# A macaron block on eight cores: a shorter warm-up, two moved steps at the start, and a last FFN worked tile by tile

## The chip, the cores and the metric

The kernel runs on the 8 cores of one Trainium2 chip, all at once, each on its own share of the batch; the cores exchange nothing. The metric is the device time of one execution in microseconds, which is that of the slowest core.

## The reference

x has shape (32, 512, 256), float32. Three residual steps follow each other, each on the layer norm of the running x: an FFN with half weight, attention, the same FFN again.

```python
def ffn(x, W_r, W_k, W_v, mu_r, mu_k):
    x_prev = concatenate([zeros(B, 1, C), x[:, :-1, :]], axis=1)
    xr = mu_r * x + (1 - mu_r) * x_prev
    xk = mu_k * x + (1 - mu_k) * x_prev
    r = sigmoid(xr @ W_r.T)
    k_act = square(relu(xk @ W_k.T))
    return r * (k_act @ W_v.T)

x = x + 0.5 * ffn(layernorm(x), ...)
x = x + attention(layernorm(x), Wq, Wk, Wv, Wo, bo)   # scores of each position over the 16 heads' sums
x = x + 0.5 * ffn(layernorm(x), ...)
```

## The kernel before, in words

Each core has four batch items of 512 positions, held in SBUF as res0 to res3: 128 partitions, four tiles of positions, 256 channels. Eight FFN passes are numbered q = 0 to 7 (the first FFN of items 0 to 3, then the second FFN of items 0 to 3), and attention of an item lies between its two passes. Products run in fp32r with each operand split into a high part and a low part: ScalarE makes the high one (a copy that rounds), VectorE or GpSimd (POOL) subtracts it from the original to get the low one. `k_high`, `r_high`, `v_high` are the products with the high part of the activation, `k_low`, `r_low`, `v_low` those with its low part.

The order of the work is written out by hand for every engine: each engine's block ends in a long list of calls, and an engine works its list strictly in order, waiting on semaphores where a call needs another engine's result. SyncE (SP) issues nearly all loads and all stores, also in a written order: the first half of item 0, a wait until that has landed, the weight w_fk, item 1, w_fr, w_fv, item 2 and so on; at the end it stores each item's parts, item after item, waiting ahead of each part for the add that made it.

The start: TensorE multiplies a blank tile 29 times (`warm(29)`, L498), then waits for the identity and turns the normalised item 0 (`turn_f(0, ·)`, L311), warms eight times more and starts the first FFN's k products (`k_high(0, 0)`, L319). Ahead of the turns come VectorE's statistics and moments (L699 to L707), POOL's root (`rstd`, `shift`, L883 to L889), and the normalisation of item 0, three tiles on VectorE (L718) and the fourth on ScalarE (L544). Behind the turns ScalarE scales by mu (`scale`, L573), VectorE adds the shifted part (`mix_prev`, L742), and ScalarE rounds (`mix_high`, L582). ScalarE also splits the weights (`split_high`, L533): w_fk ahead of its normalisation, w_fr between the scaling and the rounding.

The end, q = 7: `v_high` and `v_low` (L334, L342) write tokens by channels into ps_c, two tiles at a time; ScalarE has made the gate with a tanh (L609); VectorE forms (gate + 1) times the product (`apply_gate`, L752), and adds it to res (`add_ffn`, L276); SP stores (L302). PARTS gives the pieces in which a pass is gated, added and stored: halves, but for q = 7 the first half and then tiles 2 and 3. ADD_BY names the engine of each add: of q = 6 VectorE adds the first half and POOL the second. Two tiles share one of PSUM's banks in ps_a to ps_d.

## Time and profile before

| what | us |
|---|---|
| device time, median of the timed runs | 150.69 |
| device time of the profiled execution | 150.84 |
| span of its slowest core (core 5) | 149.3 |
| spans of the eight cores | 147.5 to 149.3 |
| TensorE busy on core 5 | 141.6 (95%) |
| VectorE, ScalarE, POOL busy | 120.1, 100.7, 65.7 |

The span of a core is the time from its first to its last instruction; the device time of the same execution is 1.5 us longer than the longest span. Engines in the rows: PE is TensorE's products, PEld its weight loads, DVE VectorE, ACT ScalarE, POOL GpSimd, SPq the DMA issues of SyncE. A blank product shows as two records. All times within a core are counted from its first instruction.

### The profile page before, as it was taken

To read this page: it belongs to the slowest core of one execution; us is meant where nothing else is said; L and a number is where in the kernel's file an instruction comes from. 1 tells how busy PE (TensorE), PEld (TensorE's weight loads), DVE (VectorE), ACT (ScalarE), POOL (GpSimd) and SP (SyncE) were. 2 spreads that over 40 slices of the span, in tenths; PEclk is the share of its full clock that TensorE was granted. 3 is DMA by queue.
4 is the path that set the end of the run, shared out by engine and by line. 5 is a ranking of instruction groups with operands and counts; after the bars stand their busy time and mean duration, and the time that the engine had idled before them with its cause. 6 is when DMAs were issued, how large, how long until landed. Compare 5 with 4: busy or idle time off the path is not lost.

```text
span 149.3 us, 3628 instructions; the slowest of 8 cores (147.5 to 149.3 us)
## 1 busy us (share of the span) xinstructions
PE 141.6 (95%) x1038; PEld 133.1 (89%) x1038; DVE 120.1 (80%) x277; ACT 100.7 (67%) x172; POOL 65.7 (44%) x61
## 2 busy tenths in 40 slices
PE   6995999999999999999999999999999999999990
PEld 6995698899989999979999988999988999889990
DVE  0448999997975969997988989798887799888673
ACT  2137999998986994206993068693597967799520
POOL 1052779556395560973219537900073613700040
PEclk9999999999999999999999999999999999999999
DMA  2489940000000000000000000000000000017015
GB/s 61 110 217 289 306 151 2 0 0 4 0 2 4 0 2 0 2 4 0 4 0 0 0 2 4 0 0 0 4 2 0 0 7 0 0 34 250 2 70 211
DMA packets 5969, 6.52 MB, mean 44 GB/s; under 512 B 576, under 2 KB 5056, under 8 KB 5952
## 3 DMA queue, kind: packets, MB, share of 16 engines
q1 hardware_dynamic: 5392, 5.97, 13.3%
q10 hardware_dynamic: 560, 0.33, 0.8%
q8 instruction: 9, 0.15, 0.4%
q14 instruction: 8, 0.07, 0.1%
HBM read 4.20 MB, written 2.10 MB: 42 GB/s over the span
## 4 chain that ended last, share of the span: by engine, by line
PE 84%; DMA 7%; issue 3%; ACT 1%; DVE 1%; SPq 1%; DVEq 0%; ACTq 0%
PE ps_c L334 12%; PE ps_a L334 11%; PE ps_d L348 8%; PE ps_d L409 7%; PE ps_c L342 7%; PE ps_a L342 6%; PE ps_c L319 5%; PE ps_b L311 4%; DMA w_fr<-in_f_wr 4%; PE ps_b L334 4%; PE ps_b L319 3%; DMA res<-in_x 3%; PE ps_a L475 3%; PE ps_b L342 3%; PE ps_c L325 2%
## 5 line engine op out<-in xcount | busy, mean ns | idle before, releaser
L276 POOL TENSOR_TENSOR res<-res,gate 128x512 f32<-128x512 f32 x5 | 7.1, 1419 | 21.0 <-DVE gate L752 21.0
L699 DVE BATCH_NORM_STATS2 stats<-res 128x6 f32<-128x256 f32 x32 | 11.6, 413 | 5.8 <-DMA res<-in_x 5.6
L883 POOL TENSOR_SCALAR neg_mean<-mean_var 128x4 f32<-128x4 f32 x8 | 1.8, 228 | 27.4 <-DVE mean_var L705 27.4
L498 PE MATMUL ps_d<-blank 128*128 128x128 f32 x74 | 11.0, 321 | 1.4 <-POOL blank L891 1.4
L498 PEld LDWEIGHTS ps_d<-blank 128*128 128x128 f32 x74 | 10.8, 236 | 1.4 <-issue 1.4
L238 POOL TENSOR_TENSOR mix0r_l<-mix0r,mix0r_h 128x1024 fp32r<-128x1024 f32 x4 | 10.0, 2510 | 3.6 <-ACT mix0r_h L582 3.6
L537 ACT ACTIVATE z_f<-res,shift,rstd 128x256 f32<-128x256 f32 x20 | 10.7, 598 | 0.8 <-POOL shift L889 0.8
L409 PE MATMUL ps_d<-z_a 128*128 128x256 f32 (+1 forms) x64 | 11.3, 329 | 0.0
L409 PEld LDWEIGHTS ps_d<-z_a 128*128 128x128 f32 x64 | 10.0, 191 | 1.2 <-issue 0.3
L268 POOL TENSOR_TENSOR res<-res,bo_all 128x1024 f32<-128x1024 f32 x4 | 9.5, 2386 | 2.9 <-ACT z_a L537 2.9
L245 DVE TENSOR_TENSOR act_l<-act_k,act_h 128x1024 fp32r<-128x1024 f32 x8 | 9.7, 1216 | 1.1 <-ACT act_k L600 1.1
L238 POOL TENSOR_TENSOR mix1r_l<-mix1r,mix1r_h 128x1024 fp32r<-128x1024 f32 x3 | 8.0, 2653 | 4.7 <-ACT mix1r_h L582 4.7
L276 DVE TENSOR_TENSOR res<-res,gate 128x512 f32<-128x512 f32 (+1 forms) x12 | 9.5, 824 | 0.2
L597 ACT ACTIVATE act_h<-act_k 128x1024 fp32r<-128x1024 f32 x8 | 8.5, 1062 | 0.1
L600 ACT ACTIVATE act_k<-act_k 128x1024 f32<-128x1024 f32 x8 | 8.5, 1066 | 0.0
L642 ACT ACTIVATE prob<-ps_d,low 128x16 f32<-128x16 f32 x4 | 1.1, 274 | 11.0 <-DVE low L790 11.0
L885 POOL TENSOR_TENSOR rstd<-var,minus_half 128x4 f32<-128x4 f32 x8 | 8.3, 1037 | 0.2
L334 PE MATMUL ps_c<-w_fv_h,act_h 128*128 128x256 f32 x32 | 8.2, 288 | 0.0
L334 PE MATMUL ps_c<-w_fv_l,act_h 128*128 128x256 f32 x32 | 8.0, 283 | 0.0
L609 ACT ACTIVATE gate<-ps_a 128x1024 f32<-128x1024 f32 x5 | 5.1, 1022 | 3.5 <-PE ps_a L342 3.5
L238 POOL TENSOR_TENSOR mix1k_l<-mix1k,mix1k_h 128x1024 fp32r<-128x1024 f32 x3 | 7.2, 2401 | 0.0
L311 PE MATMUL ps_b<-constants,z_f 128*128 128x128 f32 x48 | 6.8, 275 | 0.1
(221 smaller groups left out, 507.9 us busy)
## 6 DMA issues: line engine op xcount, KB each, us to landing
res<-in_x SPq DMA_DIRECT2D x7, 256.0 KB, 7.9
out<-res SPq DMA_DIRECT2D x7, 256.0 KB, 2.7
res<-in_x ACTq DMA_DIRECT2D x1, 256.0 KB, 5.0
w_fk<-in_f_wk SPq DMA_DIRECT2D x1, 256.0 KB, 2.9
w_fr<-in_f_wr SPq DMA_DIRECT2D x1, 256.0 KB, 6.1
w_fv<-in_f_wv SPq DMA_DIRECT2D x1, 256.0 KB, 6.7
w_k<-in_wk SPq DMA_DIRECT2D x1, 256.0 KB, 8.5
wq_d<-in_wq SPq DMA_DIRECT2D x1, 256.0 KB, 7.6
```

The lines of the kernel that those rows point to most:

```text
L238: eng.tensor_tensor(mix_l[s][j][:, :, :], mix[s][j][:, :, :], mix_h[s][j][:, :, :].bitcast(F32), ALU.subtract).then_inc(mixed_l[j][MIX_LOW ...
L245: eng.tensor_tensor(act_l[s][:, :, :], act_k[s][:, :, :], act_h[s][:, :, :].bitcast(F32), ALU.subtract).then_inc(act_l_made[ACT_LOW_BY[q]] ...
L276: eng.tensor_tensor(stream, stream, gate[q % 2][:, part, :], ALU.add).then_inc(added[ADD_BY[2 * q + h]].sem, 1)
L311: done = pe.transpose(ps[:, c * S + t * P:c * S + (t + 1) * P], z[:, t, c * P:(c + 1) * P], ident)
L319: pe.matmul(chan(ps)[:, d, :], wp[:, c, d * P:(d + 1) * P], src_h[:, c, :], start=(c == 0 and k == 0), stop=False, skip_group_check=True)
L334: pe.matmul(tok(ps)[:, t, :], src_h[:, c, t * P:(t + 1) * P], wp[:, c, :], start=(t % 2 == 0 and c == 0 and k == 0), stop=False, skip_grou ...
L342: done = pe.matmul(tok(ps)[:, t, :], src_l[:, c, t * P:(t + 1) * P], w_h[:, c, :], start=False, stop=(c == N - 1), skip_group_check=True)
L348: done = pe.matmul(out, lhs, rhs, start=(start and i == 0), stop=(stop and i == len(terms) - 1), skip_group_check=True)
L409: done = pe.matmul(out, za[:, columns.start:columns.start + P], za[:, columns], start=(t == 0 and columns.start == 0), stop=(t == T - 1), ...
L498: pe.matmul(ps_d[:, 0:P], blank[:, :], blank[:, :], start=True, stop=True)
L537: act.activation(z[:, t, :], res[b][:, t, :], ACT.Identity, scale=rstd[n, b][:, t:t + 1], bias=shift[n, b][:, t:t + 1]).then_inc(made.sem, 1)
L699: dve.bn_stats(stats_of[n, b][:, t, :], res[b][:, t, :]).then_inc(stat[n].sem, 1)
```

## The change

Four edits:

- the warm-up ahead of the turns has 21 blank products in place of 29;
- ScalarE's list begins with its part of the normalisation of item 0, and then splits w_fk; it was the other way round;
- VectorE does each of the first two `mix_prev` ahead of one half of item 1's statistics, in place of both behind them;
- the last FFN pass, q = 7, goes by single tiles: TensorE finishes high and low part of a tile before the next, odd tiles in ps_d in place of ps_c; the gate is made in halves; four gates, four adds and four stores. ScalarE copies res3 into the PSUM tensor that q = 6 has left, and the four last adds, all on VectorE, take it from there. Both adds of q = 6 are POOL's, which first waits for the low part of q = 7's activation.

```diff
-ADD_BY = [..., "dve", "pool", "dve", "dve", "dve"]
+ADD_BY = [..., "pool", "pool", "dve", "dve", "dve", "dve"]
-    PARTS = [HALVES] * (2 * B - 1) + [[HALVES[0], slice(T - 2, T - 1), slice(T - 1, T)]]
+    PARTS = [HALVES] * (2 * B - 1) + [[slice(t, t + 1) for t in range(T)]]
+        kept_made = signal("kept_made")
+        LAST = 2 * B - 1
+        def value(q, tiles):
+            alone = q == LAST and tiles.start % 2 == 1
+            return tok(ps_d if alone else PSUM["v", q][0])[:, tiles, :]
...
             def v_high(q, h):
...
-                tokens_high(ps, WH["fv"], WL["fv"], act_h[q % 2], TILES[h])
+                if q < LAST:
+                    tokens_high(ps, WH["fv"], WL["fv"], act_h[q % 2], TILES[h])
+                    return
+                tile = act_h[q % 2][:, :, h * P:(h + 1) * P]
+                product(value(q, PARTS[q][h])[:, 0, :], [(tile[:, c, :], w[:, c, :]) for c in range(N) for w in (WH["fv"], WL["fv"])],
+                        stop=False)
             def v_low(q, h):
                 pe.wait_ge(*shared_at(act_l_made, ACT_LOW_BY, q))
-                tokens_low(PSUM["v", q][0], WH["fv"], act_l[q % 2], [HALVES[h]], v_done)
+                if q < LAST:
+                    tokens_low(PSUM["v", q][0], WH["fv"], act_l[q % 2], [HALVES[h]], v_done)
+                    return
+                tile = act_l[q % 2][:, :, h * P:(h + 1) * P]
+                product(value(q, PARTS[q][h])[:, 0, :], [(tile[:, c, :], WH["fv"][:, c, :]) for c in range(N)],
+                        start=False).then_inc(v_done.sem, 1)
...
-            warm(29)
+            warm(21)
...
-            v_low(7, 1)
+            v_low(7, 1); v_high(7, 2); v_low(7, 2); v_high(7, 3); v_low(7, 3)
...
-            def make_gate(q):
+            def make_gate(q, h=None):
...
-                act.activation(gate[q % 2][:, :, :], tok(ps), ACT.Tanh, scale=0.5).then_inc(gate_made.sem, 1)
+                act.activation(gate[q % 2][:, half, :], tok(ps)[:, half, :], ACT.Tanh, scale=0.5).then_inc(gate_made.sem, 1)
+            def keep_last(h):
+                act.wait_ge(*gated.at(LAST - 1, h + 1))
+                ps = PSUM["v", LAST - 1][0]
+                act.activation(tok(ps)[:, HALVES[h], :], res[B - 1][:, HALVES[h], :], ACT.Copy).then_inc(kept_made.sem, 1)
...
-            split_high("fk"); normalize_first(); scale(0, "k", 0); scale(0, "k", 1); split_high("fr")
+            normalize_first(); split_high("fk"); scale(0, "k", 0); scale(0, "k", 1); split_high("fr")
...
-            mix_high(7, "r", 1); square_high(7); make_gate(6); square(7); make_gate(7)
+            mix_high(7, "r", 1); square_high(7); make_gate(6); square(7); keep_last(0)
+            make_gate(7, 0); make_gate(7, 1); keep_last(1)
...
             def apply_gate(q, h):
-                dve.wait_ge(*gate_made.at(q))
-                dve.wait_ge(*v_done.at(q, min(h, 1) + 1))
+                dve.wait_ge(*gate_made.at(q, h // 2 + 1 if q == LAST else 1))
+                dve.wait_ge(*v_done.at(q, h + 1))
...
+            def add_last(h):
+                tiles = PARTS[LAST][h]
+                dve.wait_ge(*gated.at(LAST, h + 1))
+                dve.wait_ge(*kept_made.at(h // 2))
+                ps = PSUM["v", LAST - 1][0]
+                dve.tensor_tensor(res[B - 1][:, tiles, :], gate[LAST % 2][:, tiles, :], tok(ps)[:, tiles, :],
+                                  ALU.add).then_inc(added["dve"].sem, 1)
...
-            stats("1", 0, 0); stats("1", 0, 1); moments("1", 0); normalize_first(); one_less_mu(); stats("1", 1, 0)
-            stats("1", 1, 1); mix_prev(0, "k", 0); mix_prev(0, "k", 1); moments("1", 1); mix_low(dve, 0, "k")
+            stats("1", 0, 0); stats("1", 0, 1); moments("1", 0); normalize_first(); one_less_mu(); mix_prev(0, "k", 0)
+            stats("1", 1, 0); mix_prev(0, "k", 1); stats("1", 1, 1); moments("1", 1); mix_low(dve, 0, "k")
...
-            act_low(dve, 7); apply_gate(6, 1); add_ffn(dve, 6, 0); apply_gate(7, 0); add_ffn(dve, 7, 0)
-            apply_gate(7, 1); apply_gate(7, 2); add_ffn(dve, 7, 1); add_ffn(dve, 7, 2)
+            act_low(dve, 7); apply_gate(6, 1); apply_gate(7, 0); apply_gate(7, 1)
+            add_last(0); apply_gate(7, 2); add_last(1); apply_gate(7, 3); add_last(2); add_last(3)
...
-            mix_low(pool, 5, "r"); root("2", 3); mix_low(pool, 6, "r"); add_ffn(pool, 6, 1)
+            mix_low(pool, 5, "r"); root("2", 3); mix_low(pool, 6, "r")
+            pool.wait_ge(*shared_at(act_l_made, ACT_LOW_BY, 7))
+            add_ffn(pool, 6, 0); add_ffn(pool, 6, 1)
```

## Rows read from the trace of the kernel before

**Rows 1.** The page's first line: span of the slowest core, and of all cores.
```profile
span 149.3 us, 3628 instructions; the slowest of 8 cores (147.5 to 149.3 us)
```
**Rows 2.** Chain of waits, core 5, first 25 us: start, us, what.
```profile
7.13 6.11 DMA w_fr<-in_f_wr
...
13.86 0.62 ACT mix0k_h L582
```
**Rows 3.** Chain of waits, core 3, first 18 us.
```profile
1.41 8.39 PE ps_d L498 x58
```
**Rows 4.** Timeline of core 5, start: start, us, engine, line, operation; in brackets idle time before.
```profile
8.71 0.63 ACT L533 ACTIVATE w_fk_h<-w_fk 128x512 fp32r<-128x512 f32 x1 [4.57 <-DMA w_fk<-in_f_wk]
9.24 1.09 DVE L718 TENSOR_SCALAR z_f<-res,mean_var,rstd 128x256 f32<-128x256 f32 x3 [1.29 <-POOL rstd L885]
9.63 0.60 ACT L544 ACTIVATE z_f<-res,shift,rstd 128x256 f32<-128x256 f32 x1 [0.29 <-POOL shift L889]
...
10.28 1.13 PE L311 MATMUL ps_a<-constants,z_f 128*128 128x128 f32 x8
...
12.21 0.75 DVE L699 BATCH_NORM_STATS2 stats<-res 128x6 f32<-128x256 f32 x2 [0.40 <-DMA res<-in_x]
12.88 1.39 DVE L742 SCALAR_TENSOR_TENSOR mix0k<-ps_a,one_minus_mu,mix0k 128x511 f32<-128x511 f32 x2
```
**Rows 5.** Timeline of TensorE: first L319 and last L342, core 5, then core 3.
```profile
14.72 0.47 PE L319 MATMUL ps_b<-mix0k_h,w_fk_h 128*128 128x512 f32 x1 [1.53 <-ACT mix0k_h L582]
...
144.85 0.64 PE L342 MATMUL ps_c<-w_fv_h,act_l 128*128 128x256 f32 x4
...
12.94 0.47 PE L319 MATMUL ps_b<-mix0k_h,w_fk_h 128*128 128x512 f32 x1 [0.49 <-ACT mix0k_h L582]
...
143.11 0.64 PE L342 MATMUL ps_c<-w_fv_h,act_l 128*128 128x256 f32 x4
```
**Rows 6.** Windows, core 5: length, busy (records) by engine, clock, DMA share, GB/s.
```profile
1.40:4.00 2.60, 2.60 (x12) 2.60 (x13) 0.00 (x0) 1.34 (x2) 0.00 (x0) 1.00 0.51 119
...
6.00:8.00 2.00, 2.00 (x19) 2.00 (x18) 1.74 (x9) 0.00 (x0) 0.16 (x1) 1.00 0.47 124
```
**Rows 7.** Timeline of core 5, end: VectorE, ScalarE, POOL, SP's issues.
```profile
141.06 1.22 DVE L245 TENSOR_TENSOR act_l<-act_k,act_h 128x1024 fp32r<-128x1024 f32 x1
...
142.79 0.68 DVE L276 TENSOR_TENSOR res<-res,gate 128x512 f32<-128x512 f32 x1
...
142.82 1.02 ACT L609 ACTIVATE gate<-ps_a 128x1024 f32<-128x1024 f32 x1 [2.73 <-PE ps_a L342]
...
143.02 1.61 POOL L276 TENSOR_TENSOR res<-res,gate 128x512 f32<-128x512 f32 x1 [12.61 <-DVE gate L752]
...
145.59 0.75 DVE L752 SCALAR_TENSOR_TENSOR gate<-gate,ps_c 128x256 f32<-128x256 f32 x2
146.26 0.75 DVE L276 TENSOR_TENSOR res<-res,gate 128x256 f32<-128x256 f32 x2
...
146.75 0.34 SPq L302 DMA_DIRECT2D out<-res  x1
...
147.19 0.38 SPq L302 DMA_DIRECT2D out<-res  x1
```
**Rows 8.** Chain of waits, core 5, end.
```profile
144.05 0.96 PE ps_c L334 x8
```
**Rows 9.** Timeline of core 5, VectorE and then POOL, from 58.5 us.
```profile
59.36 0.69 DVE L834 TENSOR_TENSOR res<-ps_c,res 128x512 f32<-128x512 f32 x1
...
60.75 2.85 DVE L276 TENSOR_TENSOR res<-res,gate 128x512 f32<-128x512 f32 x1
...
59.41 1.29 POOL L276 TENSOR_TENSOR res<-res,gate 128x512 f32<-128x512 f32 x1 [4.68 <-DVE gate L752]
60.67 2.39 POOL L238 TENSOR_TENSOR mix1k_l<-mix1k,mix1k_h 128x1024 fp32r<-128x1024 f32 x1
```
**Rows 10.** Timeline of core 5, SP: third of three stores of 256 KB.
```profile
134.28 1.39 SPq L302 DMA_DIRECT2D out<-res  x1
```

More of the change, by code:

```diff
@@ L37 @@
 ACT_LOW_BY = ["dve", "dve", "dve", "dve", "dve", "dve", "dve", "dve"]
-ADD_BY = ["dve", "dve", "pool", "pool", "pool", "dve", "dve", "pool", "dve", "dve", "dve", "dve", "dve", "pool", "dve", "dve", "dve"]
+ADD_BY = ["dve", "dve", "pool", "pool", "pool", "dve", "dve", "pool", "dve", "dve", "dve", "dve", "pool", "pool", "dve", "dve", "dve", "dve"]
 BIAS_BY = ["pool", "pool", "pool", "pool"]
@@ L600, in square @@
                 act.activation(act_k[q % 2][:, :, :], act_k[q % 2][:, :, :], ACT.Square).then_inc(act_made.sem, 1)
-            def make_gate(q):
-                act.wait_ge(*r_done.at(q))
+            def make_gate(q, h=None):
+                half = slice(0, T) if h is None else HALVES[h]
+                act.wait_ge(*r_done.at(q, None if h is None else h + 1))
                 if q >= 2:
-                    for h in range(2):
-                        act.wait_ge(*shared_at(added, ADD_BY, 2 * (q - 2) + h))
+                    for k in range(2):
+                        act.wait_ge(*shared_at(added, ADD_BY, 2 * (q - 2) + k))
                 ps = PSUM["r", q][0]
-                act.activation(gate[q % 2][:, :, :], tok(ps), ACT.Tanh, scale=0.5).then_inc(gate_made.sem, 1)
+                act.activation(gate[q % 2][:, half, :], tok(ps)[:, half, :], ACT.Tanh, scale=0.5).then_inc(gate_made.sem, 1)
[3 more added lines that the diff above has]
+                act.activation(tok(ps)[:, HALVES[h], :], res[B - 1][:, HALVES[h], :], ACT.Copy).then_inc(kept_made.sem, 1)
             def gram_high(b):
@@ L747, in apply_gate @@
                 tiles = PARTS[q][h]
-                dve.wait_ge(*gate_made.at(q))
-                dve.wait_ge(*v_done.at(q, min(h, 1) + 1))
-                ps = PSUM["v", q][0]
+                dve.wait_ge(*gate_made.at(q, h // 2 + 1 if q == LAST else 1))
+                dve.wait_ge(*v_done.at(q, h + 1))
                 part = gate[q % 2][:, tiles, :]
-                dve.scalar_tensor_tensor(out=part, in0=part, scalar=1.0, in1=tok(ps)[:, tiles, :],
+                dve.scalar_tensor_tensor(out=part, in0=part, scalar=1.0, in1=value(q, tiles),
                                          op0=ALU.add, op1=ALU.mult).then_inc(gated.sem, 1)
```

## The prediction, made before the result was known

> **What bounds the kernel now.** I read the page's head first, then the chain of waits of the first 25 us on the slowest core, the same chain on another core, the timeline of both ends, and the windows of the warm-up.
>
> The slowest core, 5, spans 149.3 us [rows 1]; its execution took 150.84 us, 1.54 us more than the span, and the median of the timed runs is 150.69, 0.15 below it. TensorE is busy for 95% of the span. What the reader should see in [rows 5] is how little moves between the two ends: on core 5 the first product of the first FFN (L319) starts at 14.72 and the last product (L342) ends at 144.85 + 0.64 = 145.49, 130.77 later; on core 3 it is 12.94 and 143.75, 130.81. Whatever happens in between, the two cores need the same time for it, so the kernel has only two places where an edit like this one can act: what comes ahead of the first L319, and what comes behind the last L342. The change edits just these.
>
> The front. On core 5 the chain runs through loads, not through an engine [rows 2]: SP issues w_fr at 7.13, behind the first half of x, and it lands 6.11 later, at 13.24, ScalarE splits it, then makes mix0k_h at 13.86, and L319 follows at 14.72 with 1.53 us of TensorE idle before it [rows 5]. So first L319 = landing of w_fr + 1.48 us. On core 3 the chain is another one [rows 3]: there the warm-up products hold TensorE until 1.41 + 8.39 = 9.80, and the turns follow. Core 3 is 1.8 us ahead of core 5, and the slowest core sets the time.
>
> The end. After 145.49 core 5 gates two tiles (145.59), adds two (146.26 to 147.01) and SP issues their stores at 146.75 and 147.19 [rows 7]; the span ends 2.1 us after the last issue.
>
> **Warm-up of 21 in place of 29.** A product shows as two records. In the second window of [rows 6] 19 records fill 2.00 us, 0.105 each, so eight products fewer are 8 x 0.21 = 1.7 us of TensorE. On core 5 the turns follow the warm-up at 10.28 [rows 4]; it now ends near 8.6. The first normalised tile is there at about 9.24 + 0.4 = 9.6, ScalarE's tile 3 at 9.63 + 0.60 = 10.23 and VectorE's third at 10.33 [rows 4]. The turns start at 9.7 in place of 10.28, wait for these two, and are done about 0.3 us earlier. None of it reaches L319, which waits for w_fr. Value on core 5: nothing; the work that hides it is the 1.53 us in which TensorE already waits.
>
> **ScalarE normalises ahead of its first weight split.** On core 5 the split of w_fk (8.71, 0.63) ends before POOL's shift releases the normalisation at 9.63 [rows 4]: the tile comes no earlier, and the split moves behind it, to 10.2 to 10.8. Behind it in ScalarE's queue stands the scaling of mix0k, which waits for the turns and so starts about when the split ends; POOL's low part of w_fk, for which I take the 1.29 us of an operation of the same size [rows 9], is ready by 12.2, before L319. Value: nothing, on a core whose w_fk lands late up to one split of 0.63 us.
>
> **VectorE mixes ahead of the next statistics.** Two statistics take 0.75 us, and one pair waited 0.40 us for its load; the two mixes took 1.39 from 12.88 [rows 4]. With the first mix behind a scaling of half the tensor, about 11.5 in place of 12.88, mix0k is complete by about 13.5; but mix0k_h stands behind the split of w_fr in ScalarE's queue and still starts at 13.86 [rows 2]. The moved statistics then end near 14.2 and VectorE is free again before its next step, the low part of mix0k, at 15.1. Value on core 5: nothing. On a core where w_fr is early it is worth something, but there the time isn't set.
>
> **Last FFN by tiles.** TensorE issues the same 24 products in the same total: eight take 0.96 us [rows 8], so a tile of six takes 0.72, and the last still ends at 145.49. The low parts are wanted behind the first four products instead of the first eight, at about 143.1, and VectorE has them at 141.06 + 1.22 = 142.28 [rows 7]. The four gates become free to follow tile by tile: with the lag of before (145.59 - 145.49 = 0.10) tile 2 is gated at 144.87, tile 3 at 145.59. A 128x256 step takes 0.42 us and its successor starts 0.33 later, two in 0.75 [rows 7]. So: gate of tile 2 at 144.87, add of tile 1 at 145.20, gate of tile 3 at 145.59, add of tile 2 at 145.93, add of tile 3 at 146.26, done at 146.68, where before it was 147.01. One step, 0.33 us, has left the end.
>
> The adds now take res from PSUM, where ScalarE put it, while POOL does both adds of FFN 6. That this lets the two run side by side is seen in [rows 9]: beside POOL's add at 59.41 (1.29 us) VectorE's add out of PSUM at 59.36 takes 0.69, while an add with both operands in SBUF, started at 60.75 beside POOL's next operation, takes 2.85: it ends when POOL does. ScalarE's first copy lies in the 2.73 us that it idled before its last gate [rows 7], the second behind the two half gates that replace the 1.02 us one, ready by about 144.5 where the add of tile 2 wants it at 145.93; without that cover each is one more half-size step of ScalarE, about 0.6 us, ahead of an add.
>
> SP's queue decides whether the 0.33 us arrive. POOL starts behind the last low part, at 142.28 and a lag of some 0.1; two adds, the second 1.26 behind the first as 60.67 is behind 59.41 [rows 9], end at 144.97, so the second store of batch 2 goes at 145.05. Behind it in order stand tiles 0 to 3. One issue follows another after 147.19 - 146.75 = 0.44 us: 145.49, 145.93, 146.42 (its add ends at 146.35), 146.86. The last is issued 0.33 before 147.19. There is no more than 0.05 us of slack in that row. Bounds: POOL's add took 1.61 in this very place before [rows 7]; two of these make it 145.68, 146.12, 146.56, 147.00, 147.44, which is 0.25 later than before. I take 1.29, since the 1.61 stood beside VectorE's SBUF add of 142.79 that is now gone [rows 7]. And one issue can be held: the third of three 256 KB stores within 1.2 us took 1.39 us instead of 0.38 [rows 10]. Now 768 KB, one store of 256 KB and four of 128, are issued within 1.8 us. The third there had two whole stores in front of it; here at most one and two halves are, and the first of these is partly gone, so I take no hold and keep it for the range.
>
> **Sum** against the profiled time: 150.84 + 0 (front) - 0.33 (end) = 150.51; with the 0.15 between it and the median, 150.36, say 150.4.
>
> **The warm clock.** In [rows 6] the first 2.60 us hold 12 records, 0.22 each, the later 2.00 us hold 19, 0.105 each, though the granted clock reads 1.00 in both: TensorE starts at the pace of its lower level, 1.2 GHz, and reaches that of 2.4 GHz while the warm-up runs. After 1.53 us of idle time on core 5 and after 0.49 us on core 3 the first L319 takes the same 0.47 us [rows 5]: the level held. With 21 products TensorE idles first about 1.1 us ahead of the turns and, the extra eight products being over 0.3 us sooner, about 1.85 us ahead of L319. Between 1.53 and 1.85 us no row tells whether the level holds; I take that it does, as the nearest row says.
> The Trainium skill, "TensorE: Matmul & The Clock Gate", in "What's actually happening", states that the half clock is the default, that activity releases it, and that an idle stretch brings it back. By that rule a shorter warm-up with longer gaps could put the first FFN at half speed, and the sum would be that of the clock rival below in place of 150.4; the trace agrees with its first half (0.22 us a record, then 0.105), and shows no return.
>
> **The rivals.**
> Stores line up (slower than before). The place is SP's queue behind POOL's second add. It decides from the point where that add ends later than about 145.0, or where the third of the small stores is held. Price by the bounds above: 147.44 in place of 147.19, +0.25, so 150.9; with a hold of 1.0 on one issue up to 151.6. For it: no slack, five issues in a row. Against: POOL's cover is proved in [rows 9].
> The front pays. If the slowest core of the timed runs is one of core 3's kind, whose warm-up holds the turns, then the turns start as much earlier as on core 5, 10.28 - 9.7 = 0.6 us, and the time is 150.69 - 0.33 - 0.6 = 149.8. For it: three of the four edits aim there. Against: the slowest core of the profile waits for a load, and cores of core 3's kind are 1.8 us ahead.
> The clock falls before the first FFN. TensorE would run at half pace as long as at the start; [rows 6] show the low pace for at least 2.6 us, and the high one by 6.0, 4.6 us after its start. Half of that is lost: 1.3 to 2.3 us, so 151.7 to 152.7. Against: the 1.53 us that did no harm.
>
> **How the numbers follow.** Forecast (front hidden, one step of the end gone): 0.54. Stores line up: 0.25. The front pays: 0.15. The clock: 0.06. The forecast alone lies between 150.1 and 150.7. The range reaches down to 149.6, past the front's 149.8, and up to 151.2, which holds the store queue without its longest hold; left out are the clock and half of the holds, about 0.12 with what can be smaller or larger in the front. Two per cent, 3.0 us, is about what a measurement of this kernel can tell from no change. No case gains that much; the clock with a hold on top could lose it. Faster 0.02, same 0.94, slower 0.04.
>
> **What would show it.** Right: the slowest core's first L319 still 1.48 us after w_fr lands, with more idle time before it and the usual pace after it; from there 130.8 us to the last L342; the last add ending 1.2 us after it in place of 1.5; POOL's two adds at 1.29; SP's last issue at 1.4 us behind the last product in place of 1.7. Wrong: a first L319 that moved on the slowest core without w_fr, a store issue above 0.44, products at 0.22 us a record behind the turns, or low parts for which TensorE waits in the last FFN.

## The result, and the profile after

| | before | after |
|---|---|---|
| device time, median of the timed runs, us | 150.83 | 152.19 |
| device time of the profiled execution, us | 150.84 | 152.08 |
| longest span of a core, us | 149.3 | 150.5 |

The ratio after to before is 1.0077, with a 95% interval of 1.0054 to 1.0099; some executions of the kernel before, two of 165 us among them, ran in a second, slower state of the chip, and the ratios here leave such executions out. The forecast was 150.4 in a range of 149.6 to 151.2, so the change is 1.8 us worse than predicted and has the other sign: a small loss where a small gain was expected.

First the spans and granted clocks of the cores after, core by core.

```profile
core 0: 149.9 us, clock 0.986
core 1: 149.8 us, clock 0.996
...
core 4: 150.5 us, clock 0.986
...
core 6: 150.5 us, clock 0.985
core 7: 148.9 us, clock 1.000
```

Core 4 is now one of the two slowest. Its TensorE, from the first high product (L327, which was L319) to the first r product (L342) and at the last product (L356), in the timeline:

```profile
13.26 0.47 PE L327 MATMUL ps_b<-mix0k_h,w_fk_h 128*128 128x512 f32 x1 [0.97 <-ACT mix0k_h L600]
...
15.73 1.16 PE L333 MATMUL ps_b<-mix0k_l,w_fk_h 128*128 128x512 f32 x4 [0.39 <-DVE mix0k_l L246]
17.71 0.30 PE L319 MATMUL ps_a<-constants,z_f 128*128 128x128 f32 x1 [0.83 <-ACT z_f L555]
18.21 1.59 PE L319 MATMUL ps_a<-constants,z_f 128*128 128x128 f32 x7 [0.19 <-ACT z_f L555]
19.73 0.36 PE L342 MATMUL ps_c<-w_fr_h,mix0r_h 128*128 128x256 f32 x1
...
146.41 0.40 PE L356 MATMUL ps_d<-w_fv_h,act_l 128*128 128x256 f32 x2
```

Set against [rows 5]: the first high product is 1.46 us earlier than on the slowest core before (13.26 against 14.72), and the last one ends at 146.81 instead of 145.49. The way between them, 130.5 to 130.9 us on the eight cores before, is 133.55 here. It went in two pieces. From the first high product to the first r product it is 6.47 us, where the slowest core before needed 4.63 (19.35 - 14.72): +1.84, and TensorE's waits for the low part and for the second turns stand in that stretch. From there to the last product it is 127.08 instead of 126.14: +0.94. Together with 0.06 won behind the last product: -1.46 + 1.84 + 0.94 - 0.06 = +1.26, the difference of the two longest spans (150.53 and 149.27 to the hundredth). The -1.46 is not the change's doing: w_fr was there that much sooner on this core, its split (L551) starting at 11.85, where on core 5 of before (L533) it was 13.32. Core 1, which waits but has no second piece (126.02), still spans 149.8.

What TensorE waits for is seen on the other engines of core 4, VectorE, POOL and ScalarE, in the same timeline:

```profile
13.76 0.38 DVE L731 BATCH_NORM_AGGREGATE mean_var<-stats 128x2 f32<-128x6 f32 x4
14.25 0.17 DVE L733 TENSOR_SCALAR var<-mean_var 128x4 f32<-128x4 f32 x1
14.36 1.23 DVE L246 TENSOR_TENSOR mix0k_l<-mix0k,mix0k_h 128x1024 fp32r<-128x1024 f32 x1
15.50 1.40 DVE L768 SCALAR_TENSOR_TENSOR mix0r<-ps_a,one_minus_mu,mix0r 128x511 f32<-128x511 f32 x2
16.82 1.75 DVE L737 TENSOR_SCALAR z_f<-res,mean_var,rstd 128x256 f32<-128x256 f32 x2
...
14.57 1.91 POOL L919 TENSOR_TENSOR rstd<-var,minus_half 128x4 f32<-128x4 f32 x1
16.68 0.20 POOL L923 TENSOR_TENSOR shift<-neg_mean,rstd 128x4 f32<-128x4 f32 x1 [0.20 <-POOL rstd L919]
16.83 1.26 POOL L268 TENSOR_TENSOR w_fv_l<-w_fv,w_fv_h 128x512 fp32r<-128x512 f32 x1
...
16.97 1.09 ACT L555 ACTIVATE z_f<-res,shift,rstd 128x256 f32<-128x256 f32 x2 [1.57 <-POOL shift L923]
```

The moments of item 1 end with `var` at 14.42. VectorE goes straight on to the low part of mix0k at 14.36, an instruction with two operands in SBUF. POOL's rstd, which needs that var, starts 0.21 us later, on four columns, and takes 1.91 us. Its other seven instances on this core, and all eight on core 5 of the kernel before, take 1.04. The groups of rstd after, core 4:

```profile
L919 POOL TENSOR_TENSOR rstd<-var,minus_half x8: 1036/1036/1908, 7.2 to 124.2; 128x4 f32<-128x4 f32 x8
```

So rstd ends 0.89 us after the low part does (16.48 against 15.59), then come shift, ScalarE's z_f (ScalarE was idle for 1.57 us), and the second turns. All eight cores show it: rstd 1.90 to 1.91, 0.82 to 0.85 us of TensorE waiting ahead of the turns, where before it was 0.14 to 0.27. A second lengthening follows: VectorE's two z_f at 16.82, pushed beside POOL's split of w_fv at 16.83, take 1.75, against 0.78 on the same core with the old order (after_stats_first, below).

The second piece is the clock. Windows of core 4 (length, busy time and records of each engine, granted clock, DMA share, GB/s):

```profile
16.00:18.00 2.00, 1.17 (x5) 0.51 (x3) 2.00 (x3) 1.03 (x3) 1.79 (x3) 1.00 0.89 273
...
20.50:21.00 0.50, 0.50 (x4) 0.50 (x4) 0.50 (x2) 0.50 (x2) 0.50 (x1) 0.50 0.12 33
22.50:23.00 0.50, 0.50 (x5) 0.50 (x4) 0.50 (x1) 0.50 (x2) 0.50 (x1) 0.50 0.00 0
23.50:24.00 0.50, 0.50 (x6) 0.50 (x6) 0.50 (x1) 0.50 (x3) 0.30 (x2) 1.00 0.00 0
```

Behind the stretch with the waits (1.17 of 2.00 us busy) the granted clock is 0.50, that is 1.2 GHz, and later 2.4 GHz again. Cores 0, 4 and 6 show this; the other five don't. Below, a core that does so is said to lose the clock; its mean granted clock over the execution is then under 0.99.

The end, SP's issues on core 4, and VectorE's last two adds and POOL's two ahead of them:

```profile
143.80 2.54 POOL L284 TENSOR_TENSOR res<-res,gate 128x512 f32<-128x512 f32 x2 [12.07 <-DVE act_l L253]
147.25 0.74 DVE L867 TENSOR_TENSOR res<-gate,ps_b 128x256 f32<-128x256 f32 x2
...
146.42 0.37 SPq L310 DMA_DIRECT2D out<-res  x1
146.88 0.42 SPq L310 DMA_DIRECT2D out<-res  x1
147.39 0.40 SPq L310 DMA_DIRECT2D out<-res  x1
147.88 0.42 SPq L310 DMA_DIRECT2D out<-res  x1
148.39 0.39 SPq L310 DMA_DIRECT2D out<-res  x1
```

The last add ends 1.18 us after the last product (147.99 - 146.81), as forecast, and POOL's adds take 1.30 and 1.29 (the second starts before the first has ended). But the last issue comes 1.58 after it, where before it was 1.70 [rows 7]; the span ends 3.65 to 3.79 us after the last product on the eight cores, before 3.75 to 3.81.

### The profile page after: what moved, and what is told of

Same layout as the page of the kernel before. It is cut to its first block, busy times and chain, and to the rows that moved or that the text cites. A ratio compares the mean times of both kernels' runs of the same rounds, so it can differ in the third digit from the quotient of the medians.

```text
span 150.5 us, 3624 instructions; the slowest of 8 cores (148.9 to 150.5 us)
## 1 busy us (share of the span) xinstructions
PE 142.2 (94%) x1022; PEld 132.9 (88%) x1022; DVE 120.5 (80%) x278; ACT 101.8 (68%) x175; POOL 67.7 (45%) x62
## 4 chain that ended last, share of the span: by engine, by line
PE 82%; DVE 5%; issue 4%; DMA 2%; POOL 2%; ACT 2%; DVEq 1%; ACTq 0%; POOLq 0%
PE ps_c L342 11%; PE ps_a L342 11%; PE ps_d L356 8%; PE ps_d L427 7%; PE ps_a L350 6%; PE ps_c L350 6%; PE ps_c L327 4%; PE ps_b L319 4%; PE ps_b L342 4%; PE ps_a L493 3%; PE ps_b L350 3%; DMA res<-in_x 2%; PE ps_c L333 2%; PE ps_a L319 2%; DVE stats L725 2%
## 5 line engine op out<-in xcount | busy, mean ns | idle before, releaser
L284 POOL TENSOR_TENSOR res<-res,gate 128x512 f32<-128x512 f32 x6 | 8.0, 1345 | 20.5 <-DVE act_l L253 12.1
L516 PE MATMUL ps_d<-blank 128*128 128x128 f32 x58 | 9.3, 334 | 1.4 <-POOL blank L925 1.4
L516 PEld LDWEIGHTS ps_d<-blank 128*128 128x128 f32 x58 | 9.0, 249 | 1.4 <-issue 1.4
L919 POOL TENSOR_TENSOR rstd<-var,minus_half 128x4 f32<-128x4 f32 x8 | 9.2, 1146 | 0.2
L284 DVE TENSOR_TENSOR res<-res,gate 128x512 f32<-128x512 f32 x8 | 7.4, 960 | 0.1
L628 ACT ACTIVATE gate<-ps_a 128x1024 f32<-128x1024 f32 (+1 forms) x6 | 5.2, 882 | 2.4 <-PE ps_a L350 2.4
L319 PE MATMUL ps_b<-constants,z_f 128*128 128x128 f32 x48 | 6.7, 275 | 0.0
L662 ACT ACTIVATE gram_k<-ps_d 128x512 f32<-128x512 f32 x4 | 2.4, 599 | 6.0 <-PE ps_d L356 6.0
L777 DVE SCALAR_TENSOR_TENSOR gate<-gate,ps_b 128x512 f32<-128x512 f32 x6 | 4.0, 680 | 2.9 <-ACT gate L628 1.7
```

The source lines that it names most:

```text
L284: eng.tensor_tensor(stream, stream, gate[q % 2][:, part, :], ALU.add).then_inc(added[ADD_BY[2 * q + h]].sem, 1)
L319: done = pe.transpose(ps[:, c * S + t * P:c * S + (t + 1) * P], z[:, t, c * P:(c + 1) * P], ident)
L516: pe.matmul(ps_d[:, 0:P], blank[:, :], blank[:, :], start=True, stop=True)
```

## The experiments

Two theories first. L, the order: VectorE's new order puts moments directly ahead of the low part of mix0k, the low part overtakes POOL's rstd and holds it, and all that follows comes from there. W, the warm-up: with 21 products TensorE waits longer ahead of the first high product, and the clock falls for that. L says that the order alone makes the loss, W that 29 products undo it.

**The change with the old order on VectorE** (after_stats_first).

```diff
-            ...; normalize_first(); one_less_mu(); mix_prev(0, "k", 0)
-            stats("1", 1, 0); mix_prev(0, "k", 1); stats("1", 1, 1); moments("1", 1); mix_low(dve, 0, "k")
+            ...; normalize_first(); one_less_mu(); stats("1", 1, 0)
+            stats("1", 1, 1); mix_prev(0, "k", 0); mix_prev(0, "k", 1); moments("1", 1); mix_low(dve, 0, "k")
```

> The changed kernel with VectorE's order at the start put back: both halves of item 1's statistics ahead of the two mixes. Theory L (the order): behind the moved statistics VectorE starts the low part of mix0k just ahead of POOL's rstd of item 1, which then takes 1.91 us in place of 1.04, and TensorE waits 0.83 us for item 1's tile. With the order back rstd takes 1.04 again, the wait ahead of the second turns is at most 0.3 us, no core's clock falls behind them, and the time is 150.2 to 150.7. Theory W (the warm-up): the clock falls because TensorE now does eight products less ahead of the first FFN; it still falls on some cores to a granted mean of about 0.986, and the time is 151.3 to 152.

Measured: 151.15 beside 150.81, ratio 1.0007 (0.9963 to 1.0050), above L's range and below W's. The way is 130.60 to 130.92 us on all cores, the wait for the low part is gone, and in the profiled execution clocks are 0.995 or more. VectorE and POOL of core 4:

```profile
13.34 0.17 DVE L733 TENSOR_SCALAR var<-mean_var 128x4 f32<-128x4 f32 x1
14.27 1.23 DVE L246 TENSOR_TENSOR mix0k_l<-mix0k,mix0k_h 128x1024 fp32r<-128x1024 f32 x1 [0.76 <-ACT mix0k_h L600]
...
13.66 1.04 POOL L919 TENSOR_TENSOR rstd<-var,minus_half 128x4 f32<-128x4 f32 x1
14.90 0.66 POOL L923 TENSOR_TENSOR shift<-neg_mean,rstd 128x4 f32<-128x4 f32 x1 [0.20 <-POOL rstd L919]
```

In the old order the low part has to wait for mix0k_h, 0.76 us here, and that idle time of VectorE is what lets rstd go first. The same holding is seen in small on the next line: shift, 0.20 us by itself, starts beside the low part and ends at 15.56, when that ends at 15.50. In the time the other three edits together come out as no difference: neither the shorter warm-up, nor ScalarE's order, nor the tail can be told from nothing.

In the clock they can. Over the executions that the ratios count, 9 of 80 cores (eight in each of ten executions) have a mean granted clock under 0.99 here, 3 of 152 in the kernel before in the same rounds, and none of 80 in before_tail (below), which has 29 products and ScalarE's old order. So theory W holds in small: the shorter warm-up and ScalarE's order, which no run separates, cost the clock on about one core in nine, and five of the ten executions had such a core. These five took 151.45 us in the mean and the others 150.61; this is not the price of the clock alone, since a core whose loads land late may both wait longer and be late anyway.

**The change with 29 products** (after_warm29).

```diff
-            warm(21)
+            warm(29)
```

> The changed kernel with a warm-up of 29 products again. Theory L: rstd still takes 1.9 us, TensorE still waits 0.8 us ahead of the second turns; a little fewer clock falls at best, 151.5 to 152.2. Theory W: no core's granted clock falls below 0.99, 150.5 to 150.9.

Measured: 152.63, ratio 1.0122 (1.0079 to 1.0166). rstd takes 1.90 to 1.91, the second turns wait 0.80 to 0.84, the way is 131.97 to 133.63, and cores still lose the clock (0.983 on one). The clock falls no less often than with 21: 16 of 48 cores are under 0.99, in the change 51 of 176. W falls as the cause of the loss.

**The kernel before with the new order alone** (before_mix_first): the first diff's lines the other way round.

> The kernel before with VectorE's new order at the start and nothing else. Theory L: rstd of item 1 takes about 1.9 us, TensorE waits some 0.8 us ahead of the second turns, the way from the first L319 to the last product grows from 130.8 to about 132, and the time to 151.3 to 152. Theory W: no change, 150.6 to 151.

Measured: 152.80, ratio 1.0137 (1.0094 to 1.0180). POOL of core 0, where var ends at 15.22 and the low part starts at 15.16:

```profile
15.37 1.91 POOL L885 TENSOR_TENSOR rstd<-var,minus_half 128x4 f32<-128x4 f32 x1
```

One edit of the four makes the whole loss. Core 3 of this run spans 150.8 at a clock of 0.999: the waits cost that much without the clock. Here and with 29 products the times lie above L's ranges too, and the ratio is higher than that of the change: in the new order the statistics stand behind the mixes, these behind the turns and so behind the warm-up, and item 1's rstd starts at 14.72 to 16.18 us in these two runs against 13.88 to 14.98 in the change. Whether the shorter warm-up gives a part of the loss back is not shown, as the change itself was not run in these rounds.

**The kernel before with the last FFN by tiles alone** (before_tail): the change's edits to ADD_BY, PARTS, v, gate and adds.

> The kernel before with the last FFN by tiles and nothing else: the start is that of before in all three lists. Theory of the forecast: 0.33 us less, 150.5. Theory of SP's queue, as the changed kernel's trace reads: stores in line follow each other at 0.49 to 0.51 us, not at 0.44, the last issue comes 1.58 us behind the last product in place of 1.70, so 0.1 less, 150.7. The start is undisturbed: rstd at 1.04, the way from the first L319 to the last product 130.8.

Measured: 151.04, ratio 1.0012 (0.9972 to 1.0052). The last add ends 1.19 us after the last product and the span 3.65 to 3.72: 0.1 us won there, too little to be seen in the time.

**One instruction between moments and low part** (after_spacer). If rstd only has to start first, then a short VectorE instruction with a single input, on top of the change, must cure it.

```diff
+            def spacer():
+                dve.bn_stats(spare[:, :], res[0][:, 0, :])
...
-            stats("1", 1, 0); mix_prev(0, "k", 1); stats("1", 1, 1); moments("1", 1); mix_low(dve, 0, "k")
+            stats("1", 1, 0); mix_prev(0, "k", 1); stats("1", 1, 1); moments("1", 1); spacer(); mix_low(dve, 0, "k")
```

> The changed kernel, with one more VectorE statistics instruction (256 columns, one input, into a scratch tile nobody reads) between the moments of batch element 1 and the first low part of mix0k; everything else, the moved statistics among it, stays. Theory L (VectorE's low part, with two SBUF inputs, starts 0.2 us before POOL's rstd and holds it): the spacer lets rstd start first, so rstd takes 1.04 us again in place of 1.91, the second turns wait 0.1 to 0.4 us in place of 0.83, the way from the first high product to the last product is 130.5 to 131.0 us, the clock stays, and the time is 150.4 to 151.2 us, although VectorE has one instruction more. Theory M (it is the moved statistics themselves that come too late, by mixing ahead of them): the rstd of element 1 comes no earlier than in the changed kernel, so nothing is won: way 131.9 or more, time 152 to 153 us.

Measured: 151.12 beside 151.18, ratio 1.0012 (0.9978 to 1.0045). VectorE and POOL of core 1:

```profile
13.64 0.42 DVE L872 BATCH_NORM_STATS2 spare<-res 128x6 f32<-128x256 f32 x1
13.98 1.21 DVE L247 TENSOR_TENSOR mix0k_l<-mix0k,mix0k_h 128x1024 fp32r<-128x1024 f32 x1
...
13.88 1.04 POOL L923 TENSOR_TENSOR rstd<-var,minus_half 128x4 f32<-128x4 f32 x1
```

More work on VectorE, and the loss is gone: the low part starts 0.10 us behind rstd instead of 0.21 ahead of it, rstd takes 1.04 and the turns wait 0.14 to 0.29. The way did not come back wholly (130.67 to 132.18; expected up to 131.0), since TensorE still waits up to 0.88 for the low part, which stands behind the moved statistics and the moments; that wait is not rstd's doing. L stands for the time. The low part itself, which starts second here, is no longer than elsewhere: between these two the holding goes one way only.

The Trainium skill, "SBUF — State Buffer", in "SBUF: two separate sides", describes a pair of ports that VectorE and GpSimd share: a VectorE instruction with two SBUF inputs and a GpSimd one that reads SBUF exclude each other, and whichever starts first has the pair throughout. With VectorE first the trace agrees (rstd 1.91 when the low part starts first), and with a long GpSimd instruction first as well (VectorE's add of 2.85 us in [rows 9]). With rstd first it does not: the low part takes 1.20 to 1.22 us on the eight cores, as elsewhere. The measurement decides: for a GpSimd instruction this small, only one of the two orders costs.

**The second mix behind the moments** (after_moments_mix1): another way to let rstd go first, with no added instruction.

```diff
-            stats("1", 1, 0); mix_prev(0, "k", 1); stats("1", 1, 1); moments("1", 1); mix_low(dve, 0, "k")
+            stats("1", 1, 0); stats("1", 1, 1); moments("1", 1); mix_prev(0, "k", 1); mix_low(dve, 0, "k")
```

> The changed kernel with only the second half of VectorE's first mix put behind the moments of batch element 1 (order: mix, statistics, statistics, moments, mix, low part), so that the low part must again wait for ScalarE's high part of the second half, and POOL's rstd of element 1 starts ahead of it by that wait. Theory L: rstd 1.04 us, wait before the second turns 0 to 0.4 us, way 130.5 to 131.0 us, time 150.3 to 151.2 us, with the change's first mix half still ahead of the statistics. Theory M (mixing ahead of the statistics as such costs): half of the loss stays, about 151.5 us.

Measured: 151.86 beside 151.18, ratio 1.0069 (1.0032 to 1.0107). TensorE of core 7, the first high products:

```profile
14.07 0.47 PE L327 MATMUL ps_b<-mix0k_h,w_fk_h 128*128 128x512 f32 x1 [1.49 <-ACT mix0k_h L600]
...
15.71 0.47 PE L327 MATMUL ps_b<-mix0k_h,w_fk_h 128*128 128x512 f32 x1 [0.48 <-ACT mix0k_h L600]
```

rstd is at 1.04 and the turns wait at most 0.29, as L said, but the time is not: the wait now stands in the middle of the high products, since the second half of mix0k comes behind two statistics and the moments. Three cores also lose the clock behind it (0.986 to 0.989). My expectation had left that out.

**ScalarE's high parts ahead of w_fr** (mix_ahead_of_fr). On the slowest core of before the landing of w_fr holds the first high product; this takes mix0k_h out from behind it.

```diff
-            ...; scale(0, "k", 1); split_high("fr")
-            mix_high(0, "k", 0); mix_high(0, "k", 1); split_high("fv"); ...
+            ...; scale(0, "k", 1); mix_high(0, "k", 0)
+            mix_high(0, "k", 1); split_high("fr"); split_high("fv"); ...
-            ...; one_less_mu(); mix_prev(0, "k", 0)
-            stats("1", 1, 0); mix_prev(0, "k", 1); stats("1", 1, 1); moments("1", 1); mix_low(dve, 0, "k")
+            ...; one_less_mu(); stats("1", 1, 0)
+            stats("1", 1, 1); moments("1", 1); mix_prev(0, "k", 0); mix_prev(0, "k", 1); mix_low(dve, 0, "k")
```

> The changed kernel with VectorE's order statistics, statistics, moments, mix, mix, low part, and ScalarE's two first high parts of mix0k put ahead of its high split of w_fr, which waits for that weight's landing. Theory F (on the slowest core only the landing of w_fr holds the first high product, through ScalarE's order): the first high product no longer follows w_fr by 1.4 us on any core, starts 0.3 to 1.0 us earlier on the cores where it came last (14.6 us before), rstd stays at 1.04 us, the way is 130.6 to 131.3 us since r's products now may wait for the split of w_fr, and the time is 0.3 to 0.8 us under the kernel before. Rival: what is won at the front is lost before the first r product, which needs w_fr as well, and the time is that of the kernel before within 0.3 us.

Measured: 152.37, ratio 1.0073 (1.0031 to 1.0114). TensorE still idles 1.1 to 2.5 us ahead of the first high product, and the slowest core, 7, loses the clock behind 2.52 us of it (0.989). VectorE of core 0 shows why it idles:

```profile
11.63 0.75 DVE L725 BATCH_NORM_STATS2 stats<-res 128x6 f32<-128x256 f32 x2 [1.10 <-DMA res<-in_x]
...
13.10 1.41 DVE L768 SCALAR_TENSOR_TENSOR mix0k<-ps_a,one_minus_mu,mix0k 128x511 f32<-128x511 f32 x2
```

The mixes now wait behind statistics, and these for the second half of item 1's x. So one queue was opened and the other closed: here, mixing ahead of the statistics is what is needed.

**Both** (new_start, then new_start_turns). VectorE mixes ahead of the second statistics, as the change does, with the first mix for r between moments and low part as a useful spacer; ScalarE's high parts stand ahead of w_fr. The two differ in one pair of VectorE's steps.

```diff
-            ...; scale(0, "k", 1); split_high("fr")
-            mix_high(0, "k", 0); mix_high(0, "k", 1); split_high("fv"); scale(0, "r", 0); scale(0, "r", 1)
+            ...; scale(0, "k", 1); mix_high(0, "k", 0)
+            mix_high(0, "k", 1); scale(0, "r", 0); scale(0, "r", 1); split_high("fr"); split_high("fv")
-            ...; one_less_mu(); mix_prev(0, "k", 0)
-            stats("1", 1, 0); mix_prev(0, "k", 1); stats("1", 1, 1); moments("1", 1); mix_low(dve, 0, "k")
-            mix_prev(0, "r", 0); mix_prev(0, "r", 1); normalize_f(1, 1); split_low(dve, "fr"); ...
+            ...; one_less_mu(); stats("1", 1, 0)
+            mix_prev(0, "k", 0); mix_prev(0, "k", 1); stats("1", 1, 1); moments("1", 1); mix_prev(0, "r", 0)
+            mix_low(dve, 0, "k"); normalize_f(1, 1); mix_prev(0, "r", 1); split_low(dve, "fr"); ...
...
-            mix_low(dve, 0, "k"); normalize_f(1, 1); mix_prev(0, "r", 1); split_low(dve, "fr"); ...
+            mix_low(dve, 0, "k"); mix_prev(0, "r", 1); normalize_f(1, 1); split_low(dve, "fr"); ...
```

> The changed kernel with another order at the start. VectorE: first half of the statistics of element 1, both mixes for k, second half of the statistics, moments, first mix for r (it reads PSUM, and lets POOL's rstd start ahead), low part of mix0k, its share of z_f of element 1, second mix for r. ScalarE: both high parts of mix0k and both scales for r ahead of the high split of w_fr. Theory L with theory F (the two chains at the start, k's through ScalarE's queue behind the landing of w_fr and the second turns' through the statistics, bind together, so that both must be shortened): rstd takes 1.04 us, the first high product comes 0.5 to 1.2 us after the end of the first turns and warm-ups on every core, the wait before the second turns is under 0.5 us, the first r product on the slowest core comes 0.5 to 1.0 us earlier than with the old order, and the time is 0.4 to 1.0 us under the kernel before (149.8 to 150.4 beside 150.8). Rival (the landing of x's second half of element 1 binds whatever the order): no difference from the kernel before within 0.3 us. Rival (scattered waits shift to the r products, and the clock falls): 152 us.

> The kernel with the new start order, with one pair of VectorE's steps changed back: the second mix for r ahead of its share of z_f of element 1. In the run of the new start the second turns waited 1.22 us on every core for that mix, since they write the PSUM bank that it reads. Expected: the wait before the second turns falls from 1.22 to 0 to 0.4 us, the wait for the low part of mix0k stays near 1.0 us, the way from the first high product to the last product falls from 132.6 to 131.4 to 131.9 us, the first r product comes about 1 us earlier against the first high product, and the time is 0.7 to 1.2 us under that of the new start by their ratios to the kernel before, that is 0.4 to 0.9 us under the kernel before. Rival (the landing of x sets the slowest core whatever the order): the kernel before within 0.3 us.

Measured: new_start 151.83 beside 151.51, ratio 1.0024 (0.9991 to 1.0058). The first high product follows the warm-up by 0.4 us on every core, but the second turns wait 1.22 us everywhere, TensorE of core 0:

```profile
17.61 0.55 PE L319 MATMUL ps_a<-constants,z_f 128*128 128x128 f32 x3 [1.22 <-DVE mix0r L768]
```

The turns write the bank that the second mix for r still has to read. With that pair changed back, new_start_turns measures 151.01 beside 151.83, ratio 0.9939 (0.9912 to 0.9966): 0.8 us faster than the kernel before by the medians, about what was expected (0.4 to 0.9). The kernel before measured 151.83 only in these rounds, in the others 150.81 to 151.51, and 9 of its 16 executions here had a core under 0.99; without executions that had one, the means are 150.81 (8 of 12) and 151.50 (7 of 16), so 0.7 us do not hang on the clock. TensorE of its core 0, first high product, low part, first r product:

```profile
12.29 0.47 PE L327 MATMUL ps_b<-mix0k_h,w_fk_h 128*128 128x512 f32 x1 [0.39 <-ACT mix0k_h L600]
15.41 1.16 PE L333 MATMUL ps_b<-mix0k_l,w_fk_h 128*128 128x512 f32 x4 [1.02 <-DVE mix0k_l L246]
...
18.20 0.36 PE L342 MATMUL ps_c<-w_fr_h,mix0r_h 128*128 128x256 f32 x1
```

The wait before the turns is 0 on all cores. The first r product comes at 18.14 to 18.88 on the eight cores; before it was 17.67 to 19.35, after the change 19.02 to 20.14. By its interval it is faster than the kernel before, which only one other version here is (stats_first_two_queues, next); it was not run beside the change, whose ratio is 1.0077.

**SP's pitch at the end**, the time from one issue to the next (stats_first_two_queues, stats_first_last_by_sp). Both are the change with the old VectorE order, and ScalarE, idle by then, issues two of the last four stores: the second and fourth tile in the first run, the first and third in the second.

```diff
+            for h in (1, 3):
+                part = PARTS[LAST][h]
+                act.wait_ge(*shared_at(added, ADD_BY, 2 * LAST + h))
+                act.dma_start(out_t[B - 1][:, part, :], res[B - 1][:, part, :]).then_inc(x_stored.sem, 16)
```

> The changed kernel with VectorE's old start order (as in the first experiment) and the stores of the second and fourth tile of the last FFN issued from ScalarE's queue, idle by then, in place of SP's. If SP's pitch of about 0.5 us between issues in a line is what took the gain of the last FFN by tiles: the last issue follows the last product by about 1.2 to 1.3 us in place of 1.58, the span ends 3.3 to 3.45 us after the last product in place of 3.63 to 3.75, and the time is about 0.3 us under that of the kernel with the old start order (151.15 there; about 150.5 to 150.9 here by its ratio). If the transfers themselves set the end (rival), the issue moves and the span's end stays at 3.6 to 3.75.

> As the kernel with the old start order and two queues for the last four stores, but with the queues changed over: ScalarE issues the stores of the first and third tile, SP those of the second and fourth. In the run before, ScalarE's two issues took 0.70 us each where SP's take 0.34 to 0.42, and the last store was one of ScalarE's. Theory Q (the end follows the end of the last issue, and an issue of ScalarE costs twice one of SP's): SP's last issue now starts about 1.3 us after the last product in place of 1.58, is 0.34 us long, and the span ends 3.35 to 3.5 us after the last product in place of 3.63 to 3.79; the time is 0.2 to 0.3 us less. Rival (the transfer or its report sets the end, whoever issues): 3.6 to 3.75 again.

The 0.70 us per issue of ScalarE in the second text is a misreading: a row of two instructions gives the stretch from the first's start to the second's end. Shown alone, ScalarE's last issue of the first run's core 0 is as long as one of SP's:

```profile
144.41 0.34 SPq L312 DMA_DIRECT2D out<-res  x1
144.74 0.35 ACTq L713 DMA_DIRECT2D out<-res  x1
```

It starts 1.27 us after the last product (143.47) instead of 1.58, so the pitch is gone, and the span still ends 3.65 to 3.78 after it, as with SP alone (3.65 to 3.74). In the second run the last issue starts at 1.26 and the span ends 3.91 to 4.69 after the last product. By the ratios, 0.9947 (0.9908 to 0.9987) and 1.0026 (0.9989 to 1.0062), with an unchanged tail at 1.0007; since the ends of the spans show nothing won, I don't credit the 0.9947 to the queues; what makes it stays open. The rival holds for two queues: an issue 0.31 us sooner did not end the span sooner. From last issue to the span's end it is 2.05 to 2.19 us before and after the change, 2.38 to 2.51 on the cores of the first run, 2.65 to 3.43 in the second. What makes the landing later beside a second queue is not shown.

Both edits together (new_start_last_by_sp):

> Both edits of the two runs beside it: the new start order, and the stores of the first and third of the last tiles issued from ScalarE's queue. The two ends are far apart in the kernel, so the differences should add: if each gives what its theory says, 0.6 to 1.2 us under the kernel before (149.6 to 150.2 beside 150.8); if the start gives nothing, 0.2 to 0.3 us under it.

Measured: 152.47, ratio 1.0076 (1.0040 to 1.0112), slower than new_start alone, with the long end of the second run: 3.95 to 5.00 us.

## Why the prediction was wrong

- "Whatever happens in between, the two cores need the same time for it": true of the work, 130.48 to 130.95 us in after_stats_first and before_tail, which keep the old order at the start, but not of the change, which edits the first microseconds of that way too. In the changed kernel the moments start behind the first high product on seven of eight cores, and the low part on all. Taking the front to end at the first high product was the frame in which the miss could happen.
- **The step that failed** is "VectorE mixes ahead of the next statistics", costed at nothing with "VectorE is free again before its next step, the low part of mix0k". I asked when VectorE would be free, and not what else waited for the moved moments: POOL's rstd of item 1, shift, ScalarE's z_f, the second turns. The 0.26 us that VectorE used to wait for mix0k_h in front of the low part was what let rstd start 0.11 us ahead of it. Price in place of nothing: +1.84 us in the stretch up to the first r product on core 4. By the starts in the rows, 0.54 of it lie ahead of the low part's products, 0.74 between these and the second turns, 0.56 in the turns. The last two follow rstd; the first is the low part's own place behind the moved statistics, as the spacer's run shows. [rows 9] showed such a case in one direction, VectorE's add held beside POOL; I used it for the end and not for the start.
- Warm-up and ScalarE's order, worth nothing: in the time it can't be told from that (1.0007 with both and the tail), but the term was not free, since the clock was lost on 9 of 80 cores instead of none. The first high product still follows the split of w_fr: 13.26 - 11.85 = 1.41 us on core 4, 1.40 on core 1.
- Last FFN by tiles, -0.33: the gates and adds came as worked out (1.18 against 1.2; POOL 1.30 and 1.29 against 1.29). The term that was mis-sized is SP's pitch: 0.46 to 0.51 us instead of 0.44 between issues in a line, four of them, so the last issue came at +1.58 where the sum had 1.37 and before had 1.70. That is about a third of the way from the forecast to the rival "stores line up", though that rival named a late add of POOL or a held issue, and neither came. The end of the span moved by about 0.1 (0.06 between the two slowest cores) where the issue moved by 0.12; whether 0.33 on one queue would have arrived is not shown, and the 0.31 that two queues gave did not. (The sum's own terms put the end of POOL's second add at 144.93, not 144.97; the last issue does not hang on it.)
- The clock: rated 0.06, for the gap ahead of the first high product. In the changed kernel's trace it fell on three cores, but not there: behind the new waits, with 29 products too, and it costs 0.94 us on core 4, less than the rival's 1.3 to 2.3. The place that I named did show it once, on one of the 24 traced cores of the three runs with the old order and 21 products: core 6 of stats_first_last_by_sp, TensorE of the start,

```profile
14.21 0.51 PE L329 MATMUL ps_b<-mix0k_h,w_fk_h 128*128 128x512 f32 x1 [1.89 <-ACT mix0k_h L602]
14.52 0.63 PE L329 MATMUL ps_b<-mix0k_h,w_fk_l 128*128 128x512 f32 x1
...
17.08 0.63 PE L329 MATMUL ps_b<-mix0k_h,w_fk_l 128*128 128x512 f32 x1
17.51 0.81 PE L335 MATMUL ps_b<-mix0k_l,w_fk_h 128*128 128x512 f32 x2
```

  where the eight high products need 3.30 us (17.51 - 14.21) and not the 1.9 of the other cores, and the way is 131.21 instead of 130.6 to 130.8. So my "between 1.53 and 1.85 no row tells" was the right doubt, about a price of half a microsecond on that core; 1.83 us of waiting in the other such run did no harm. A second of the 24, core 1 of stats_first_two_queues, lost it sooner: TensorE idled for 2.13 us ahead of the first turns, where I had worked out 1.1 and no price, and the granted clock is 0.50 from 11.50 to 14.00; the eight warm-up products behind the turns take 3.52 us instead of 1.95. There it was hidden, as w_fr's split began only at 14.12. And that the trace of before shows no return holds only while TensorE has work: on its core 1 the clock is 0.50 from 146.50 to 147.50, behind the last product at 144.18, where it costs nothing. What decides which core loses it is open: core 0 of new_start waits as long as core 5 there (2.35 and 2.47 us not busy from 12 to 18) and keeps it, core 5 doesn't.
- The range: on the slow side it held the late store queue at the end, and for the start nothing; the clock was left out. A moved step with four engines behind it should have had a bound of its own.

## What to carry to other kernels

When a step is moved, list who waits for its result, on every engine, and whose instruction it now stands in front of; an idle stretch of an engine can be what keeps two others in the right order. Where VectorE has an instruction with two SBUF inputs next in its queue and a small GpSimd step is about to become ready, put something between them that reads PSUM or has one input, as the first mix for r does here. A sooner store issue need not be a sooner end: look at the time from issue to landing first.

## What the runs showed of the hardware

- A GpSimd instruction on 128x4 elements grew from 1.04 to 1.91 us when a 1.23 us VectorE subtraction of two SBUF tensors had started 0.21 us before it. Started 0.10 us after it, the subtraction kept its 1.21 us, and so did rstd its 1.04.
- On core 4 the granted clock fell not during the waits but behind them, with TensorE busy again: at 1.00 while 16.00 to 18.00 was busy for 1.17 us of 2.00, and at 0.50 in 20.50 to 21.00.
- Stores of 128 KB issued sooner and from two queues landed later after their issue: the end of the span followed the last issue by 2.05 to 2.19 us with SP alone, and by 2.38 to 3.43 with ScalarE's queue beside it.
